# A decoder layer with routed experts: the last row stores and the gate stores move from SyncE's queue to ScalarE's

**Profiler page.** One profiled execution on the slowest core, in us unless ns is written; L12 is line 12 of the kernel. 1 busy time (PEld: TensorE's weight loads), 2 busy tenths in 40 slices (PEclk: granted clock), 3 DMA queues, 4 the chain that ended last, 5 costly groups with the idle time before them and its releaser, 6 DMA issues.

```text
span 440.4 us, 10594 instructions
## 1 busy us (share of the span) xinstructions
PE 382.2 (87%) x3317; PEld 312.0 (71%) x3318; DVE 304.3 (69%) x1004; ACT 254.5 (58%) x653; POOL 134.4 (31%) x204
## 2 busy tenths in 40 slices
PE   8999999989999999999999999721199999999910
PEld 4556666676788878888888887611199999999900
DVE  3899999856865556755576556769247777777735
ACT  3555555636555454885488557373166666666605
POOL 5333321110011111111111111017446777777410
PEclk9999999999999999999999999955579999999975
DMA  5999860000445454545454400039311121112142
GB/s 123 206 230 224 227 244 1 0 1 3 129 105 147 128 142 121 150 118 148 110 148 117 132 1 1 1 92 253 40 37 40 45 53 41 50 41 51 31 138 113
DMA packets 31059, 43.86 MB, mean 100 GB/s; under 512 B 12290, under 2 KB 23685, under 8 KB 31012
## 3 DMA queue, kind: packets, MB, share of 16 engines
q1 hardware_dynamic: 28628, 38.92, 34.7%
q0 software_dynamic: 2240, 4.28, 4.1%
q10 hardware_dynamic: 144, 0.07, 0.1%
HBM read 38.41 MB, written 5.16 MB: 99 GB/s over the span
## 4 chain that ended last, share of the span: by engine, by line
PE 74%; DVE 10%; SPq 4%; issue 3%; ACT 3%; DMA 3%; POOL 1%; DVEq 0%; ACTq 0%; POOLq 0%
PE PS L1309 15%; PE PS L1112 10%; PE PS L1053 9%; PE PS L1083 9%; PE PS L1319 7%; PE PS L1067 5%; PE PS L1143 5%; PE PS L1028 4%; DVE mx L1398 2%; PE PS L984 2%; SPq L499 2%; SPq L492 2%; DVE phi L1409 1%; PE PS L1019 1%; DMA wide<-expert_rows 1%
## 5 line engine op out<-in xcount | busy, mean ns | idle before, releaser
L1309 PE MATMUL PS<-xgT,arena 128*128 128x128 f32 x560 | 70.6, 281 | 0.0
L1309 PEld LDWEIGHTS PS<-xgT,arena 128*128 128x128 f32 x560 | 67.7, 198 | 0.0
L800 ACT ACTIVATE mid<-PS,nm 128x500 f32<-128x500 f32 x48 | 31.9, 673 | 45.5 <-DVE nm L1530 45.5
L1053 PE MATMUL PS<-ident,arena 125*128 125x125 f32 x384 | 51.5, 275 | 1.5 <-DVE turned L1517 0.8
L601 POOL TENSOR_TENSOR rm_all<-rs,nm 128x1 f32<-128x1 f32 x16 | 3.7, 231 | 154.4 <-DVE nm L1530 154.4
L1083 PEld LDWEIGHTS PS<-arena,mid 125*64 125x64 f32 x768 | 42.9, 137 | 8.4 <-issue 8.3
L923 ACT ACTIVATE turned<-PS,b1c 128x128 f32<-128x128 f32 x140 | 39.9, 368 | 11.6 <-PE PS L1309 11.3
L1053 PEld LDWEIGHTS PS<-ident,arena 125*128 125x128 f32 x384 | 41.2, 140 | 7.0 <-issue 3.4
L1746 DVE SCALAR_TENSOR_TENSOR turned<-PS,b1c,turned 128x128 f32<-128x128 f32 x140 | 39.3, 343 | 9.1 <-ACT turned L923 5.1
L1083 PE MATMUL PS<-arena,mid 125*64 125x128 f32 x768 | 45.2, 273 | 0.0
L1112 PE MATMUL PS<-turned,xw 128*64 128x500 f32 x192 | 43.8, 591 | 1.0 <-issue 1.0
(11 more groups left out here) (235 smaller groups left out, 721.2 us busy)
## 6 DMA issues: line engine op xcount, KB each, us to landing
arena<-in_ctx SPq DMA_DIRECT2D x32, 672.0 KB
w1s<-in_L_ffn_W SPq DMA_DIRECT2D x8, 512.0 KB, 8.2
arena<-in_ctx SPq DMA_DIRECT2D x32, 78.0 KB
arena<-in_L_ffn_W SPq DMA_DIRECT2D x8, 256.0 KB, 4.9
x_rows<-zu SPq DMA_DIRECT2D x4, 336.0 KB
wide<-expert_rows SPq DMA_DIRECT2D x4, 320.0 KB, 4.8
wide<-in_x SPq DMA_DIRECT2D x2, 448.0 KB
out<-wide SPq DMA_DIRECT2D x3, 256.0 KB, 2.0
```

The costliest lines, as they stand in the source:

```text
L1053: last = pe.transpose(psC[:, g % 2, c * JP:(c + 1) * JP], cx[0:JP, k, g // 3, (g % 3) * CG + c], ident[0:JP, 0:JP])
L1309: last = pe.matmul(PS[:, 1 + 2 * u + half, c * P:(c + 1) * P], w1t[:, u, half * F + c * P:half * F + (c + 1) * P], xgT[:, u], start=True, ...
```

**Starting point.**

| what | value |
|---|---|
| median of 3 runs | 441.95 us (441.80 to 441.99) |
| the profiled execution | 442.19 us, span 440.4 us |
| busy over the span | PE 87%, DVE 69%, ACT 58%, POOL 31% |
| rows of pairs 8 to 15 scaled (ACT L715) | 289.98 to 292.42 us |
| rows 0 to 11 issued (SyncE L492, 4 transfers, 336 KB) | from 291.28 us, 4.40 us |
| ScalarE's last table load before the routing (L770) with its use | 293.97 to 295.46 us |
| gates made (POOL L638) | 297.09 us |
| one-hot part of ScalarE (L902 x8, L905) | 299.75 to 302.20, 302.23 to 303.38 us |
| DMA engines, 303 to 309.6 us | at least 9 tenths busy |
| first gather (POOL L656) | starts at 314.40 us |
| first copy of expert weights by VectorE (L1737) | 312.04 us |

**Task.**

```python
def reference(x, ctx_1024, ...):
    x = _layernorm(x + _L0_attn_ref(x, ...))             # linear attention, 16 heads, 32 features
    x = _layernorm(x + _L0_xattn_ref(x, ctx_1024, ...))  # similarity with 1500 context rows
    x = _layernorm(x + _L0_ffn_ref(x, ...))              # 8 experts, the best 2 for each row

def _L0_ffn_ref(x, ...):
    h = gelu_kernel(layernorm(x @ Wr1 + br1) * ln_scale + ln_bias)
    routing_probs = softmax(h @ Wr2 + br2)
    top_k_probs, top_k_indices = top_k(routing_probs, 2)
    expert_mask = one_hot(top_k_indices) * (top_k_probs / sum(top_k_probs))
    for e in range(8):
        x1, x2 = split(x @ W1[e] + b1[e])                # 128 -> 2 x 512
        y = (x1 * gelu_kernel(x2)) @ W2[e] + b2[e]       # 512 -> 128
        output = output + y * expert_mask[e]
    return output
```

**Patch.** The stores of the rows of pairs 12 to 15 and of the gates are issued by ScalarE, after it has loaded its Gelu table and before L902. SyncE keeps the rows of pairs 0 to 11 and the second weights. The transfers, their sizes and the semaphores are the same.

```diff
+        def store_rows(eng, first, end):
+            for b in range(2):
+                for c in range(2):
+                    eng.dma_start(rows2[b, c, :, first:end, 0:D],
+                                  x2[b * HALF:b * HALF + T, first:end, :]).then_inc(d_rows_stored, 16)
...
             sp.wait_ge(d_rows_normed, 3)
-            store_rows(0, 12)
+            store_rows(sp, 0, 12)
             sp.wait_ge(b_values, PAIRS)
             for e in range(E):
                 sp.dma_start(w2s[:, e], a["L0_ffn_W2"][e].rearrange("(f p) n -> p f n", p=P)).then_inc(w2_loaded, 16)
-            sp.wait_ge(d_rows_normed, len(FINISHED))
-            store_rows(12, PAIRS)
-            sp.wait_ge(r_gates, 1)
-            for b in range(2):
-                for c in range(2):
-                    sp.dma_start(rows2[b, c, :, :, D:], gates[b * HALF:b * HALF + T, 0]).then_inc(d_gates_stored, 16)
...
             ready_table(ACT.Gelu_apprx_tanh)
+
+            act.wait_ge(d_rows_normed, len(FINISHED))
+            store_rows(act, 12, PAIRS)
+            act.wait_ge(r_gates, 1)
+            for b in range(2):
+                for c in range(2):
+                    act.dma_start(rows2[b, c, :, :, D:], gates[b * HALF:b * HALF + T, 0]).then_inc(d_gates_stored, 16)
 
             act.wait_ge(r_minus_place, 1)
             for n in range(NC):
```

More of the change, by code:

```diff
@@ L438, in build @@
         XT_PARTS = [(0, 1), (1, 4), (4, PAIRS)]
+        rows2 = x2d.rearrange("(c t b i) d -> b c i t d", c=2, t=PAIRS, b=2)
+        def store_rows(eng, first, end):
[3 more added lines that the diff above has]
+                                  x2[b * HALF:b * HALF + T, first:end, :]).then_inc(d_rows_stored, 16)
         @block.sync
@@ L485, in _ @@
                     load_ctx(p0 + k, k)
-            rows2 = x2d.rearrange("(c t b i) d -> b c i t d", c=2, t=PAIRS, b=2)
-            def store_rows(first, end):
-                for b in range(2):
-                    for c in range(2):
-                        sp.dma_start(rows2[b, c, :, first:end, 0:D],
-                                     x2[b * HALF:b * HALF + T, first:end, :]).then_inc(d_rows_stored, 16)
             sp.wait_ge(d_rows_normed, 3)
-            store_rows(0, 12)
+            store_rows(sp, 0, 12)
             sp.wait_ge(b_values, PAIRS)
```

**After the run.** Change in run time: -0.55%.

The changed kernel takes 439.56 us (median of 6 runs, 438.58 to 440.52) against 441.97 us before (6 runs, 441.80 to 442.21). The ratio is 0.9945, with a 95% interval from 0.9927 to 0.9962: 2.41 us less. Run again beside the kernel before on another occasion it gave 0.9942 (0.9926 to 0.9959). The profiled execution took 439.46 us, with a span of 437.7 us (before: 442.19 and 440.4).

What follows compares the result with a forecast made beforehand. The prediction took the wait of GpSimd's first gather for the last store to DRAM as the bound; 3.05 us off that path, less 0.2 us taken back, gave 439.1 us, with a range of 438.4 to 440.9.

Steps and rivals of the forecast that it cites:

- That the gather waits for the gates' landing, so that earlier gates make the kernel faster: Before the experts: GpSimd's first gather waits for the gates' transfer, landing near 313.5 us, and follows 0.84 us later.
- That ScalarE issues all stores by about 302 us, at the prices they had on SyncE, and that the gates land near 306 to 308: ScalarE's store issues: from 295.5 us, 2.92 us for rows and 3.52 for gates; landing near 306 to 308 us.
- That the index becomes the gather's last release: At the first gather: the index, which VectorE writes at 310.51 us, replaces the gates' landing as releaser.
- That ScalarE's one-hot part has 3.3 us of slack: ScalarE's L902 starts near 302 us, L905 ends near 305.7; TensorE needs it only at 309.06, leaving 3.3 us.
- the strongest risk: Issues stall on ScalarE: eight at 1.9 us each, gather about 2.1 us later than before, 444.0 us; slower: chance 0.05.
- The sum of 3.05 us less 0.2: Path to the first gather: 313.56 less 310.51 gives 3.05 us off, with 0.2 us taken back.
- The 0.2 us that I took off for VectorE's copy of weights: At the first gather: VectorE's copy of the first weights falls on the gather's descriptor work, costing 0.2 us.
- That all of it reaches the end: Expert stage: a TensorE chain from the first gather on, so all 3.05 us should reach the kernel's end.

**Why the prediction was right, and what it mis-sized.**

**The main cause.** The kernel became 2.41 us faster because the gates, the last data that the first gather waits for, are no longer issued behind the 2 MB of second weights. Their landing moved from 313.49 to 310.97 us and the gather from 314.40 to 311.87. Two runs isolate this. With only the late rows moved to ScalarE and the gates left behind the weights, the gather stayed where it was (22.07 us behind a fixed instruction of the router, against 22.02) and the time was 441.54 us against 442.33, which can't be told apart. With everything kept on SyncE and the weights put last, the gather came 3.58 us earlier and the ratio was 0.9930 (0.9904 to 0.9956), no worse than the change's 0.9945 (0.9927 to 0.9962). The order did it; the second queue was not needed.

**That the gather waits for the gates' landing, so that earlier gates make the kernel faster:** right. The forecast was 439.1 us, the median 439.56.

**That ScalarE issues all stores by about 302 us, at the prices they had on SyncE, and that the gates land near 306 to 308:** this step failed. The issues began three microseconds earlier than forecast, at 292.41, but took 5.00 and 8.63 us in place of 2.92 and 3.52 and ended at 306.08, and the gates landed at 310.97. SyncE's own issues of the weights, at the same time, took 11.01 us in place of 8.50. The prices had been read while one queue alone issued. Full DMA engines are not by themselves the difference: before, the profile's DMA share was 1.03 or more in every microsecond from 304 to 309 us, while the stores were issued at the old prices. With seven of the eight transfers of second weights left out, the gates' four issues still took 6.69 us on ScalarE, but the gates landed at 306.17 us. So the weights sharing the engines made the landing late, and explain only about 2 of the 5 us by which the gates' issues were dearer; the rest is open. The Trainium skill says in "DMA: Bandwidth & Descriptors", section "Issuing engines are not separate DMA queues", that transfers started by different engines run on the same 16 DMA engines and interleave, and that starting them on several engines saves only issue time. The traces agree with the first part: while both queues issued, both groups of issues stretched, and the DMA share was 0.84 or more in every microsecond from 297 to 309 us. No issue time was saved here: the stores held ScalarE's sequencer for 13.7 us (292.41 to 306.08), where SyncE had spent 6.4 us on the same eight stores.

**That the index becomes the gather's last release:** this failed by a little. A gather that waits for the index alone follows it by 0.31 us, as two runs with early gates show (all stores on SyncE with the weights last, and seven of the eight weight transfers left out), and one that waits for the gates follows their landing by 0.90 or 0.91 us. In the changed kernel it followed the landing by 0.90 us, in both of its traces; the index, done at 311.27 us, would have let it start at about 311.58 instead of 311.87.

**That ScalarE's one-hot part has 3.3 us of slack:** the slack was there, but the delay was more than twice what was forecast. ScalarE's last one-hot activation (L905) was to end at 305.7 and ended at 309.76, past GpSimd's last product at 308.87, so TensorE's last eight matmuls of the table and the index came late. Counted from the router's instruction the index was ready at 19.09 us instead of 18.13. When the one-hot part was put ahead of the gates, it was back at 18.13, but then the gates landed at 312.86 and held the gather until 313.76 (440.29 us, ratio 0.9960). The mechanism by which I said the time could end slower, issues that stall on ScalarE, was the one at work: the eight issues took 13.7 us, of the 15.2 (8 times 1.9) that I had called the strongest risk. The time did not end slower, because the issues had begun three microseconds earlier than I assumed and because the late index stayed just hidden behind the gates.

**The sum of 3.05 us less 0.2:** the measured gain is 2.41 us, and that the two are close is in part luck. In the profiled pair the gather moved by 2.53 us, which is the 2.52 us of the gates' landing. The sum had set landing against index as if the gather followed both equally soon; where the index really was the last release, the gather moved by 3.58 us. The 0.2 us that I took off for VectorE's copy of weights is not seen: the gather's descriptor work took 1.27 us in both.

**That all of it reaches the end:** only by way of the clock. The second gather landed after 3.21 us instead of 2.56, so TensorE's first expert matmul came only 1.87 us earlier (318.84 to 316.97). The granted clock was 0.50 (1.2 GHz) throughout the routing, where TensorE runs only short bursts, and rose to 1.00 at about 323.8 us before and 320.2 us after. This earlier rise, relative to the work, gave 0.83 us, and from the third tile on (325.96 against 323.26) the difference is 2.70 us, that of the two spans. How late the rise comes is not set by the order of the stores: it differs between the two traces of the changed kernel, and over seven traces of the kernel and its variants it came 2.6 to 5.6 us behind the first expert matmul. The Trainium skill, in "TensorE: Matmul & The Clock Gate", Part 1, says that the number of slow matmuls at a start varies from run to run of one kernel; the two traces of the changed kernel, with 3.2 and 2.6 us, agree. In four of the six other traces the end moved against the kernel before, within 0.12 us, by what the first expert matmul moved plus half of what the rise came sooner behind it (changed kernel: 1.67 + 0.9 = 2.57, measured 2.50 us from the router's instruction). The other two, with the earliest gathers, gained 0.3 to 0.4 us less than that, which stays open. With TensorE kept busy by twelve extra matmuls just before the experts, the first tile took 1.96 us in place of 3.50, and the time was 438.30 us against 439.34 for the changed kernel beside it.

**Why the medians fell by 2.4 us when the first expert matmul moved by only 1.7:** the clocks of all runs suggest the rest. The mean granted clock over the span gives the time at 1.2 GHz, on average 54.7 us in 33 runs of the kernel before and 52.0 us in 16 runs of the changed kernel. Of these 2.7 us, 1.7 are the shorter wait for the gathers; the other 1.0 us, at half speed, is worth 0.5 us, so that 2.2 of the 2.4 us are accounted for, an estimate. The clock is also much of the spread: of the 33 runs of the kernel before, the nine with a mean clock of 0.940 or more have a median of 441.34 us, the others 442.7 us.

**What to carry to other kernels.**

Put the small stores that a later gather waits for ahead of bulk loads that are needed later; look at the order within one queue before reaching for a second one. When stores do move to a compute engine's queue, don't price their issues from a queue that was alone: beside a second queue that issued 2 MB they took 1.7 and 2.5 times as long here, and what ScalarE computed next started at 306.12 us instead of 299.75. A profile names the releaser of a wait by inference: when two candidates lie within a microsecond, compare the delay behind each with runs in which only one of them can be it. A short stage that starts TensorE from rest had 2.6 to 5.6 us at half clock in it here, another number in each trace, so a single trace can overstate or hide a gain of a microsecond.

**What the hardware showed that I had not expected.**

- ScalarE's sequencer issued DMA ahead of its own activations. The first two row stores stand behind an Exp activation in the program, yet were issued from 292.41 us on, while its table load ran (292.24 to 293.52) and before the activation itself (293.54).
- The same four issues of gates, 28 KB each in the profile's list, took 2.97, 3.52, 5.37, 5.55, 6.69 and 8.63 us in six kernels that differ in what else was in flight and in the queue; single issues ranged from 0.3 to 3.4 us.
- GpSimd's first gather started 0.90 or 0.91 us behind the gates' landing in six traces (in three of them the profile names the gates, in the other three the index or L1732), but 0.31 us behind the index in the two in which the index was.
- A store's landing can lag far behind the start of its issue: 3.27 us before, but 5.95 us when the gates were issued beside the second weights (with the one-hot part put first), and 5.90 us in the changed kernel (305.07 to 310.97).
